# Attention rows turned by transposing DMAs of two f16 halves instead of by TensorE

### What does this kernel compute?

```python
dots = jnp.einsum('bhid,bhjd->bhij', q, k) * scale
attn = jax.nn.softmax(dots, axis=-1) * LA
attn = attn + LG * adj + LD * jnp.exp(-dist)
out  = jnp.einsum('bhij,bhjd->bhid', attn, v)
```

### What was edited?

The row stays in SBUF. ScalarE writes the high half as f16 into `phigh` (two slots), VectorE the low half into `plow`, which lies in the same bytes as the row's slot of `sm`. SP then issues one transposing DMA for each half, 128x512 f16 (128 KB), into `pt`: 64 of them a batch, 1024 in all. `pv` waits for the DMAs, a new score row waits until the low half of the row four before it has landed, and a new high half waits for the DMA of the high half two before it. The two PSUM banks `psT` and TensorE's task T are gone. The loop over the parts is written out, and one order of tasks, a new one, serves all parts; a PSUM bank's earlier user is now looked up over the whole program. `mrow` becomes f16.

```diff
+            def turn(b, g):                                  # SP
+                h, t = g // NT, g % NT
+                columns = slice(t * P, (t + 1) * P)
+                if h >= 2:
+                    sp.wait_ge(ready["pv"], b.nth(8, h - 1))
...
+                sp.wait_ge(by_act["turn"], b.nth(32, g + 1))
+                sp.dma_start_transpose(pt[:, h % 2, 0, :, columns], phigh[:, g % 2, :])\
+                    .then_inc(high_turned[g % 2], 16)
+                sp.wait_ge(by_dve["turn"], b.nth(32, g + 1))
+                sp.dma_start_transpose(pt[:, h % 2, 1, :, columns], plow[:, t, :]).then_inc(low_turned[t], 16)
...
             def turn(b, g):                                  # ScalarE
-                act.wait_ge(ready["turn"], b.nth(32, g + 1))
-                h, t = g // NT, g % NT
-                if h >= 2:
-                    act.wait_ge(ready["pv"], b.nth(8, h - 1))
-                act.activation(pt[:, h % 2, 0, :, t * P:(t + 1) * P],
-                               psT[g % 2][:].rearrange("p (j n) -> p j n", j=NT), ACT.Copy).then_inc(by_act["turn"], 1)
+                act.wait_ge(attn_done, b.nth(32, g + 1))
+                if g >= 2:
+                    act.wait_ge(high_turned[g % 2], b.nth(256, 16 * (g // 2)))
...
+                act.activation(phigh[:, g % 2, :], sm[:, g % NT, :], ACT.Copy).then_inc(by_act["turn"], 1)
...
             def score(b, g):                                 # VectorE
                 if g >= NT:
-                    dve.wait_ge(ready["turn"], b.nth(32, g - NT + 1))
+                    dve.wait_ge(low_turned[g % NT], b.nth(128, 16 * (g // NT)))
...
             def turn(b, g):                                  # VectorE
-                dve.tensor_tensor(pt[:, h % 2, 1, :, cols], psT[g % 2][:].rearrange("p (j n) -> p j n", j=NT),
-                                  pt[:, h % 2, 0, :, cols], ALU.subtract).then_inc(by_dve["turn"], 1)
+                dve.tensor_tensor(plow[:, g % NT, :], sm[:, g % NT, :], phigh[:, g % 2, :], ALU.subtract)\
+                    .then_inc(by_dve["turn"], 1)
...
-            def turn(b, g):                                  # TensorE
-                pe.wait_ge(attn_done, b.nth(32, g + 1))
...
-                for j in range(NT):
-                    last = pe.transpose(psT[g % 2][:, j * P:(j + 1) * P], sm[:, g % NT, j * P:(j + 1) * P], ident[:])
-                last.then_inc(ready["turn"], 1)
...
             def pv(b, h):                                    # TensorE
-                pe.wait_ge(by_dve["turn"], b.nth(32, NT * (h + 1)))
+                for n in range(2):
+                    pe.wait_ge(high_turned[n], b.nth(256, 32 * (h + 1)))
+                for n in range(NT):
+                    pe.wait_ge(low_turned[n], b.nth(128, 16 * (h + 1)))
```

The new order, of SP and TensorE (the same string in every part):

```diff
-        "sp": ("LJLQQQFB"),
+        "sp": ("LJLTQTTTQTTTTTTQTTTTTTTTTTTTTTTTTTTTTTFB"),
-        "pe": ("VVSSBBTBVVTBSFFFQFSQJJSJQQSSTFQTSQJSFFFTSOFBTBSFTTSBFSSOTTBBFBFBFTTSFBBSTBBSOFFTFFST"
-               "SFFSTTSFFTSOTBFTSSFBSFTSFOFBTSFTFFSTBBBSTSOFTSTFBTSBFTFTOTBTBO"),
+        "pe": ("VVVVSSBSBSBBQQFSFFSFJQQJQFQJSSJFFSOFFSBBBSFBFSSBBSFFBFFSBSOBBBFOFSFFSSFFSFSFFFSBOBSF"
+               "FSFSFBFSFBOSBSSSBFSOFBSBFBFBOO"),
```

More of the change, by code:

```diff
@@ L97 @@
     "FA": {
[L98 to L104, removed]
@@ L105 @@
-        "pe": ("SSSSVSTVSVTQVQTFFSFFQTSTFQQSQSFTOSFTSTFSTFSSTOSTTFFTSFFTFSTSFOSTSTOTSFFFTFSSTFFFSTFT"
-               "STFFFSFSTTFFFFOSSTTSSTFFOTFTFOTTO"),
+        "sp": ("LJLTQTTTQTTTTTTQTTTTTTTTTTTTTTTTTTTTTTFB"),
+        "pool": ("FBFGGGGBBBFBBFF"),
+        "act": ("VVVVSSSTQQSFFTFFJTQJQFTQSQBGGJTSJSFTFOGFSFTBBTGSBSTFTSFBBSTBFFBBBBSTFFSBTOTFSSTFFFTF"
+                "SSTOFFTSFSTFBFTSBFSTFBFTSOSTBTSSTBBTSOSTFTSFBTSSTFOTSTFFOO"),
+        "dve": ("VVVVSSMMBSINBIBMSNBTIBMNBFBQBQBFITBQQTSNMGFTSQIQNSMBMTIFFNISFMFFTFNOFITSNFBMTSIMNBIS"
+                "TNMBFTSIFBMNSFITFNSMFFFFTMFFIFINBNTSBMBTSOMIBNBBITNSBMSTIMNBBITNSFFMTSIMNOIFFTNSFMTS"
+                "IBMFNISTNBMFFSITMNFFITNSOFMTSIFMNFIFFTSNFFMSTIMNOITSNMTISNFMTSIMNINTFSMBBITNTFBOFBBO"
+                "BBBO"),
@@ L134, with __init__, parts @@
              "wo", "at", "sb", "h2t", "y", "o2", "h3t", "zp", "agg"}
-FED_BY = {"dn": "ht", "u": "m", "w1": "u", "z": "gt", "m2": "z", "x1": "m2", "qk": "h1t",
-          "y": "h2t", "o2": "y", "zp": "h3t", "agg": "zp"}
 PRODUCTS = BANK_USES | {"score", "turn", "pv"}
 class Batch:
-    def __init__(self, turn, offset):
-        self.turn, self.offset = turn, offset
+    def __init__(self, index):
+        self.index = index
     def exists(self):
-        return not isinstance(self.turn, int) or 2 * self.turn + self.offset >= 0
+        return self.index >= 0
     def before(self, n=1):
[L151 to L155, removed]
+        return Batch(self.index - n)
     @property
     def slot(self):
-        return self.offset % 2
+        return self.index % 2
     def nth(self, per, k):
[L163 to L174, removed]
+        return self.index * per + k
+def parts():
+    for part in range(BATCHES + 2):
+        stages = {"F": part, "A": part - 1, "B": part - 2}
+        yield {stage: Batch(b) for stage, b in stages.items() if 0 <= b < BATCHES}
 def tasks_of(engine, names, batches):
@@ L183, in tasks_of, with walk @@
     return [task for task in tasks if task[0] in batches]
[L186 to L190, removed]
+def walk(engine, handlers):
+    for batches in parts():
         for stage, name, *where in tasks_of(engine, handlers, batches):
@@ L244, in gnn_kernel @@
         mcol8 = sb("mcol8", [P, NT], U8)
-        mrow = sb("mrow", [P, NODES])
+        mrow = sb("mrow", [P, NODES], F16)
         mcol = sb("mcol", [P, NT])
@@ L260, in gnn_kernel @@
         sm = sb("sm", [P, NT, NODES])
+        phigh = sb("phigh", [P, 2, NODES], F16)
         smax = sb("smax", [P, NT])
@@ L288, in gnn_kernel @@
         psS = [ctx.enter_context(nc.psum_tensor(f"psS{i}", [P, 512], F32)) for i in range(2)]
-        psT = [ctx.enter_context(nc.psum_tensor(f"psT{i}", [P, 512], F32)) for i in range(2)]
         psO = ctx.enter_context(nc.psum_tensor("psO", [P, 512], F32))
@@ L310, in gnn_kernel @@
         out_stored = sem("out_stored")
+        high_turned = [sem(f"high_turned{i}") for i in range(2)]
+        low_turned = [sem(f"low_turned{i}") for i in range(NT)]
         ready = {n: sem(f"{n}_ready") for n in sorted(PRODUCTS)}
@@ L373, in gnn_kernel, with released @@
         dve_went = sem("dve_went")
[L375 to L380, removed]
+        names = {(stage, task[0]) for stage, tasks in STREAMS.values() for task in tasks if task[0] in PRODUCTS}
+        bank_uses = [(batches[task[0]].index,) + task[1:] for batches in parts()
+                     for task in tasks_of("pe", names, batches) if task[1] in BANK_USES]
+        use_of = {use: n for n, use in enumerate(bank_uses)}
         def bank_of(b, name, *where):
-            n = [task[1:] for task in current["uses"]].index((name,) + where)
-            return bank[n % BANKS][:]
+            return bank[use_of[(b.index, name) + where] % BANKS][:]
+        def released(b, name, *where):
+            sems, per = freed[name]
+            if name == "zp":
+                return sems[name], b.nth(8, 2 * where[0] + 2)
+            return sems[name], b.nth(per, use_number(name, where))
         w1full, w3full = sm[:, 0:FD, :], sm[:, FD:2 * FD, :]
@@ L392, in gnn_kernel @@
         cols3 = hbt[:].rearrange("p f n -> p (f n)").bitcast(F16).rearrange("p (c f n) -> p c f n", c=2, f=FD)
+        plow = sm[:].rearrange("p t n -> p (t n)").bitcast(F16).rearrange("p (t n) -> p t n", t=NT)[:, :, 0:NODES]
         block = ctx.enter_context(nc.Block())
@@ L466, in stack @@
                         sp.dma_start(ks[to, h, :, :], nat[rows, p % 2, 2:4, :]).then_inc(stack_in[p], 16)
+            def turn(b, g):
[3 more added lines that the diff above has]
+                    sp.wait_ge(ready["pv"], b.nth(8, h - 1))
+                    sp.sem_inc(sp_went, 1)
+                elif b.before().exists():
+                    sp.wait_ge(ready["pv"], b.before().nth(8, h + 7))
+                    sp.sem_inc(sp_went, 1)
+                sp.wait_ge(by_act["turn"], b.nth(32, g + 1))
+                sp.sem_inc(sp_went, 1)
+                sp.dma_start_transpose(pt[:, h % 2, 0, :, columns], phigh[:, g % 2, :])\
+                    .then_inc(high_turned[g % 2], 16)
+                sp.wait_ge(by_dve["turn"], b.nth(32, g + 1))
+                sp.sem_inc(sp_went, 1)
+                sp.dma_start_transpose(pt[:, h % 2, 1, :, columns], plow[:, t, :]).then_inc(low_turned[t], 16)
             def load_adjb(b):
@@ L480, in store @@
                 sp.dma_start(out[b.index].rearrange("(t p) d -> p t d", p=P), hb[:]).then_inc(out_stored, 16)
-            walk("sp", sp.Fori, {("F", "load_adj"): load_adj, ("F", "load_x"): load_x, ("F", "stack"): stack,
-                           ("A", "stack"): stack,
```

(62 more changed lines are left out.)

2 lines of the change are left out of this document (removed).

### Where does the old version spend its time?

One profiled execution on the slowest core, in us unless ns is written; L12 is line 12 of the kernel. 1 busy time (PEld: TensorE's weight loads), 2 busy tenths in 40 slices (PEclk: granted clock), 3 DMA queues, 4 the chain that ended last, 5 costly groups with the idle time before them and its releaser, 6 DMA issues.

```text
span 2441.9 us, 40861 instructions
## 1 busy us (share of the span) xinstructions
PE 2089.5 (86%) x11586; PEld 1387.0 (57%) x11586; DVE 2144.0 (88%) x5515; ACT 1576.2 (65%) x3215; POOL 652.8 (27%) x652
## 2 busy tenths in 40 slices
PE   2679799898989989898898979989898998989995
PEld 1435465565656556565665646656565655646664
DVE  3279898989989899998999989898999989899993
ACT  2357676666757576676767767665775757667662
POOL 1331321404232051422305132240413215142011
PEclk7789999999999999999999989999999999999998
DMA  4030303022040210304021030302204021130210
GB/s 102 1 79 1 97 1 91 15 51 57 1 105 1 69 39 20 87 1 106 1 67 40 11 96 1 96 10 59 49 1 105 1 72 35 23 83 1 70 32 12
DMA packets 103934, 109.22 MB, mean 45 GB/s; under 512 B 33808, under 2 KB 70288, under 8 KB 103696
## 3 DMA queue, kind: packets, MB, share of 16 engines
q1 hardware_dynamic: 103696, 106.39, 17.5%
HBM read 47.62 MB, written 8.39 MB: 23 GB/s over the span
## 4 chain that ended last, share of the span: by engine, by line
PE 37%; issue 36%; DVE 15%; POOL 7%; ACT 4%; SPq 1%; DMA 0%; POOLq 0%; DVEq 0%; ACTq 0%
PE bank L1117 5%; PE psT L1241 4%; PE bank L1173 4%; PE psS L1229 4%; PE psO L1255 3%; PE bank L1293 3%; DVE th L980 3%; PE bank L1284 2%; PE bank L1151 2%; POOL rstd L509 2%; DVE sm L941 2%; DVE th L985 2%; DVE sm L920 1%; PE bank L1166 1%; POOL hz L523 1%
## 5 line engine op out<-in xcount | busy, mean ns | idle before, releaser
L670 ACT ACTIVATE sm<-sm,nbias,escale 128x512 f32<-128x512 f32 x512 | 414.8, 810 | 211.9 <-DVE nbias L927 210.9
L941 DVE SCALAR_TENSOR_TENSOR sm<-sm,einv,adjf 128x512 f32<-128x512 f32 x512 | 417.1, 818 | 2.3 <-issue 0.2
L679 ACT ACTIVATE pt<-psT 128x512 f16<-128x512 f32 x512 | 299.3, 592 | 155.5 <-PE psT L1241 150.8
L920 DVE CUSTOM_DVE_ANT_0 sm<-psS,mbias 128x512 f32<-128x512 f32 x512 | 349.1, 684 | 47.2 <-PE psS L1229 30.9
L506 POOL TENSOR_TENSOR vpe<-moments,eps_tile 128x4 f32<-128x4 f32 x80 | 23.6, 296 | 1358.5 <-DVE moments L838 1358.5
L948 DVE TENSOR_TENSOR pt<-psT,pt 128x512 f16<-128x512 f32 x512 | 347.4, 682 | 22.9 <-ACT pt L679 21.4
L1241 PE MATMUL psT<-ident,sm 128*128 128x128 f32 x2048 | 311.5, 279 | 64.1 <-DVE sm L941 36.1
L1241 PEld LDWEIGHTS psT<-ident,sm 128*128 128x128 f32 x2048 | 249.1, 143 | 168.8 <-DVE sm L941 70.5
L1229 PE MATMUL psS<-ks,qs 128*128 128x512 f16 x1024 | 298.3, 383 | 11.7 <-DMA ks<-nat 10.3
L1255 PE MATMUL psO<-pt,vs 128*128 128x512 f16 x1024 | 241.9, 379 | 2.2 <-DVE pt L948 1.9
L1142 PE MATMUL bank<-hz,hmat 128*128 128x258 f16 x256 | 72.0, 314 | 140.4 <-DVE mm L858 110.4
(11 more groups left out here) (164 smaller groups left out, 4570.7 us busy)
## 6 DMA issues: line engine op xcount, KB each, us to landing
ks<-nat SPq DMA_DIRECT2D x256, 128.0 KB, 2.3
adjf<-in_adj_dram SPq DMA_DIRECT2D x16, 1024.0 KB, 5.6
qs<-nat SPq DMA_DIRECT2D x256, 64.0 KB, 2.0
adjb<-in_adj_dram SPq DMA_DIRECT2D x16, 1024.0 KB, 9.7
xs<-in_x_dram SPq DMA_DIRECT2D x16, 512.0 KB, 3.8
out_dram<-hb SPq DMA_DIRECT2D x16, 512.0 KB, 3.5
th<-in_L_gnn_W_dram SPq DMA_DIRECT2D x2, 512.0 KB, 5.2
adjb<-in_L_gnn_W_qkv_dram SPq DMA_DIRECT2D x4, 256.0 KB, 5.9
```

The lines of the kernel that those rows point to most:

```text
L670: act.activation(sm[:, g % NT, :], sm[:, g % NT, :], ACT.Exp, bias=nbias[:, g % NT:g % NT + 1], scale=escale[:, b.slot, g % NT:g % NT + 1] ...
L679: act.activation(pt[:, h % 2, 0, :, t * P:(t + 1) * P], psT[g % 2][:].rearrange("p (j n) -> p j n", j=NT), ACT.Copy).then_inc(by_act["turn ...
L920: dve.tensor_tensor_reduce(sm[:, g % NT, :], psS[g % 2][:], mbias[:, b.slot], 1.0, -3.4e38, ALU.add, ALU.max, smax[:, s]).then_inc(by_dve[ ...
L941: dve.scalar_tensor_tensor(sm[:, g % NT, :], sm[:, g % NT, :], einv[:, s], adjf[:, b.slot, g % NT, :], ALU.mult, ALU.add).then_inc(attn_do ...
```

### How long did it take before?

| what | before |
|---|---|
| median of 3 runs | 2446.82 us |
| span of the profiled execution | 2441.9 us |
| TensorE matmul busy | 2089.5 us (86%) |
| VectorE busy | 2144.0 us (88%) |
| ScalarE busy | 1576.2 us (65%) |
| GpSimd busy | 652.8 us (27%) |
| mean bandwidth of the DMA engines | 45 GB/s |

### What was predicted before the run?

VectorE, the fuller of two nearly full engines, was taken to bound the kernel: 5 us of idle time won back, 1 us of subtraction added, a part from 145 to about 141 us, sixteen from 2447 to about 2385 us; range 2310 to 2850.

### Faster or slower?

Change in run time: +3.1%.

The changed kernel takes 2518.47 us (median of 4 runs, 2516.54 to 2519.29) against 2447.11 us before: 1.0308 times the time, with a 95% interval of 1.0279 to 1.0336. It is 71 us slower.

A forecast was written before the change was run, and what follows sets the result against it.

The forecast's parts named there:

- What bounds the kernel: Steady stretch: two engines near full, VectorE the fuller at 465 of 500 us busy, TensorE at 440.
- TensorE's relief: Four f32 transposes of each row leave TensorE: 311.5 us in all, 19 us a part, down to about 109 us.
- The subtraction from SBUF: VectorE's subtraction, 682 ns from PSUM, at most 818 ns from SBUF: nothing to 4 us a part more, taken as 1.
- The upper bound of 818 ns: Time of VectorE's three-operand pass over SBUF, taken as the most the subtraction from SBUF could cost.
- The idle time to be won back: VectorE, with TensorE slack and a new order, wins back 5 of its 10 idle us a part.
- The DMA: 64 transposes a part fit if each takes at most about 2.2 us of queue and lands within about 8 us.
- the strongest rival: Transposes take 2.7 us each on their one queue: 173 us a part, kernel about 2850 us; nearly as likely, slower 0.43.
- The traffic: The 64 transposes of a part add 8.4 MB, 34 us more at the price of today's packets, and fit.

### Why was the prediction wrong?

**The main cause.** VectorE, the fullest engine, got no relief, and the new order leaves it idle more often. It was busy for 2144.0 us before and for 2148.3 us after; what the change took, 166 us, it took from TensorE. In a steady part VectorE works and idles as follows (between the first and the fourteenth store of the output, divided by thirteen):

| kernel | part, us | VectorE busy | VectorE idle |
|---|---|---|---|
| before | 144.7 | 133.9 | 10.7 |
| before, loop written out | 140.6 | 132.9 | 7.6 |
| eight row slots, orders of before, no transposing DMAs | 145.3 | 136.7 | 8.6 |
| changed kernel, no transposing DMAs | 146.8 | 133.5 | 13.3 |
| changed kernel | 146.8 | 133.7 | 13.1 |

The transfers themselves cost almost nothing: without the 1024 transposing DMAs and the waits for them the changed kernel took 2510.7 us instead of 2518.5, which the noise does not tell from nothing, and its idle time stayed. But of the two orders that were run with DMAs only the new one hides them. With eight row slots, so that the orders of before can run, the kernel took 2863.3 us with the DMAs, TensorE waiting for 93 of 500 us for low halves to land, and 2459.7 us without them. The landings thus cost the order, not the time of a transfer: the old order can't run with four slots held until a landing.

The second cause lies at the edges, where one order serves parts that had orders of their own. Against the kernel of before with its loop written out, the profiled execution of the changed kernel is 130 us longer: 81 us in the thirteen steady parts, 21 us ahead of the first store and 28 us behind the fourteenth. One order for all parts, put alone on the kernel with TensorE's turns and its loop written out, cost 26 us; the rest of the 49 us at the edges was not taken apart.

**The sum, in per cent of the kernel before.** Writing the loop out alone: -1.5 (2402.3 us). Rows that stay in SBUF, with eight slots, the orders of before and no DMA: +2.1 more (2459.7 us). Four slots and the one new order, still without DMA: +2.2 (2510.7 us). The DMAs: +0.3 (2518.5 us). Together +3.1; each step is uncertain by some 0.3. The second step is mostly work of VectorE (3.8 us a part more), the third its idle time (4.7 us a part more, with 3.2 us of work less) and the edges, 12 us ahead of the first store and 21 us behind the fourteenth. The two middle sizes hold for this sequence of steps. The eight-slot kernels let v and the last layer use other weights, with as many instructions of each engine.

**What bounds the kernel: right in the main.** The forecast took VectorE as the fuller engine of two, and a gain on TensorE alone gave nothing: in the orders of before, with the loop written out, moving the rows to SBUF and taking the transposes away brought TensorE from 126.9 to 117.8 us of a part, and VectorE's idle time went from 7.6 to 8.6 us. The chain of work that ended last, though, lay 37% on TensorE and 15% on VectorE before and 29% and 40% after; so before the change both engines bound the time. TensorE's granted clock was 0.94 in the steady parts after and 0.95 before, and VectorE waited for its scores for 3.2 us of 500 in both, so a slower clock is hardly what lengthened the steady part. In the part without a first stage the clock was 0.88 after and 1.00 before; what that costs there was not told apart from the order.

**TensorE's relief: right in kind, too large in size.** Taking out the f32 transposes was to free 19 us a part and bring TensorE from some 128 to 109 us. It went from 128.8 to 117.5 us, so 11 us came free. The 311.5 us of the transposes' row were misread as time of their own: their records overlap those of their neighbours, as in the timeline of TensorE in the kernel before:

```profile
1109.72 0.38 PE L1117 MATMUL bank<-cols,wqks 128*128 128x512 f16 x1
1109.94 0.60 PE L1241 MATMUL psT<-ident,sm 128*128 128x128 f32 x4
1110.38 1.89 PE L1255 MATMUL psO<-pt,vs 128*128 128x512 f16 x8
```

Of these 0.60 us only 0.28 are covered by nothing else. Without the transposes the records of the kernel before still cover 1910.8 of 2089.5 us, so they hold 179 us alone, 11 us a part. The other products took 13 us longer in all afterwards (1923.6 us), a score matmul 406 instead of 383 ns.

**The subtraction from SBUF: within the bounds, almost twice the size.** It was put at 1 us a part more and took 1.8 (738 against 682 ns, 32 a part). The reason lies with GpSimd. By start and end times in the trace of the changed kernel, 332 of the 512 subtractions ran clear of GpSimd instructions and took 681 ns in the mean; 180 overlapped one and took 842 ns, up to 2.26 us. In the kernel before, the subtraction read PSUM and took 684 ns with an overlap and 681 ns without. The upper bound of 818 ns was the mean of a pass that itself suffers so (743 ns clear of GpSimd instructions, 990 ns beside one) and is no bound: in the orders of before the subtraction from SBUF took 872 ns. In the new order the normalisation met GpSimd less and fell from 818 to 754 ns, which paid for the subtraction.

**The idle time to be won back: this step failed.** The forecast was that with TensorE slack and a new order VectorE would win back 5 of its 10 idle us a part. It lost: 10.7 us became 13.1. Written out, the loop alone had brought it to 7.6 us, so the rest of the change added 5.5 us of idle time to a part and 0.7 us of work. The step accounts for the miss: a part of 145 us was to become 141 and became 146.8, with the idle time at plus 2.4 us instead of minus 5, and the work at minus 0.3 instead of plus 1. The waits are short handovers. Of the 46 idle us of a stretch of 500, VectorE waited 12.2 us for ScalarE's head output, 9.4 us for its part of v, 4.3 us for its part of q and k, and 4.9 us for its high half. With only the loop written out it was 3.6 and 2.1 us for the first two, no wait for the third among those listed, and 5.1 us for the last, so the waits that grew are those outside the turning of a row. Exchanging the head output with its neighbour in five places of VectorE's list changed nothing (2517.1 us). I had treated the order as free to improve. It was not: a row's slot is now held through ScalarE's copy, VectorE's subtraction and a landing of 2.4 us, so a new row must come after the subtraction of the fourth before it, where the order of before had it up to two rows earlier. That this constraint is what makes the new order fit the other stages worse is argued from the lists; no second order with four slots was run.

**The DMA, and the strongest rival: the step was right, the rival did not come.** The forecast allowed a transposing DMA 2.2 us of its queue and named 2.7 us, a figure without a row under it, as the way to 2850 us. (Sixteen parts of 173 instead of 145 us would be 2895 us.) SP's queue spent 1.19 us on each (median), and each landed in 2.4 to 2.5 us. The traffic was put at 34 us a part, at the price of plain packets; the share shows 45 (45.6% of 2517.1 us less 17.5% of 2441.9, or 720 us, over 1024 DMAs is 0.70 us each). The Trainium skill, Advanced Engine Details and Errata, section X-Bar Transpose (TRN2), has transposing DMAs as fast as regular ones. For the landing the trace agrees (2.4 to 2.5 us against 2.4 for a plain 128 KB); for the engines' time it does not quite: 0.70 us against 0.53 us for the same bytes at the packets of before. The size of the packets goes with the difference: a transposing DMA moves as 512 packets of 256 bytes, at 21 ns each, and the plain 256-byte packets of the kernel before took 20 ns; most bytes of before went in packets of 1024 and 2048 bytes, at 63 and 124 ns. The kernel of 2863 us came near the rival's figure by luck: no transposing DMA took 2.7 us of the queue there (1.19 us, median).

**Overlooked: two parts of the diff.** Writing the loop out gained 40 us by itself (2402.3 against 2441.9 us). The single order cost at the edges: put alone on the kernel with TensorE's turns it took 26 us (2428.6 against 2402.3 us; 23 us by the ratios to the kernel before), and the trace has 12 us more ahead of the first store and 119 instead of 100 us in the part without a first stage. The forecast multiplied a steady part by sixteen and so could see neither.

**What stays open.** No order was searched for eight slots with the DMAs, nor a second one for four slots, so whether some order both hides the landings and keeps VectorE as full as before was not tried. Keeping separate orders for the edges of the changed kernel was not tried either. Of the 40 us that the loop cost, about 20 lie in the parts right behind its turns, where TensorE stood still for 1.9 to 2.7 us a time; the others aren't located.

### What carries over to other kernels?

Ask first which engine is fuller, and what of the change shortens its list; a relief of the second engine is worth only the waits that it causes, and those must be seen in the waits of the first. Records of an engine can overlap, so ask how much time would be left without a group before taking its busy time as a gain. When work moves to a DMA, price not only the transfer but how long each buffer is now held: if the old order reads or writes a slot within that time, the order has to change, and its fit to every stage is part of the price. Judge the edges of a pipeline apart from its steady part, and a rewritten loop apart from what is put into it.

### What did the runs show of the hardware?

- TensorE's branch took 3.4 to 4.1 us at the first six turns of the loop, the other engines' 0.05 to 0.07 us, and TensorE stood still for 1.9 to 2.7 us. At the seventh, the last, its branch took 0.08 us. The kernel written out had no such gap.
- A VectorE instruction with two inputs in SBUF was held until a GpSimd instruction beside it ended: 2.43 us instead of 0.68. In that run the 185 of 512 subtractions that overlapped one took 1.21 us in the mean, the others 0.68. The pass of the same run that reads PSUM and SBUF (the new row's scores and mask) took 0.68 us with and without an overlap. The Trainium skill, SBUF — State Buffer, section Who interferes with whom, says that a VectorE instruction with two SBUF inputs contends with a GpSimd instruction that reads SBUF, for a port pair that is locked to one of them at a time; the trace agrees, with the end of the subtraction 0.55 us behind that of GpSimd's.
- A transposing DMA of 128x512 f16 from SBUF to SBUF held SP's queue for 1.2 us, where a plain one of 64 or 128 KB held it for 0.60 us when issued back to back. The timeline of SP's queue in the changed kernel (start, duration):

```profile
1071.89 0.60 SPq L459 DMA_DIRECT2D qs<-nat  x1
1072.53 0.60 SPq L460 DMA_DIRECT2D ks<-nat  x1
1073.31 1.21 SPq L473 DMA_TRANSPOSE pt<-phigh  x1
1074.64 1.20 SPq L477 DMA_TRANSPOSE pt<-sm  x1
```
